# Attention scores in two half arrays: one maximum and one exponential over two PSUM banks

## The diff under test

The 16 heads are split into two sides of 8. Queries and keys of side 0 stand on partitions 0 to 63 and those of side 1 on partitions 64 to 127. Of the nine part products six are kept (48 rows), and with 8 rows for the maxima a side contracts 56 rows for the maxima products and 64 for the scores. Each score product becomes a pair, one for each side, into two banks of PSUM. One VectorE maximum reads both banks, and one ScalarE exponential reads both banks, so both psM and psS, of two banks as before, hold one result at a time instead of two in turn. The one-hot rows for the causal mask and the five key copies go; on the diagonal the mask is now added by a pair of products of its own ahead of the scores, and in the maxima by four products of 64 rows instead of one of 128. The DMAs that lay out the queries are 12 a quarter of half the heads (9 before), those for the maxima 6 a tile (3 before), and the copy of the keys goes. The orders of all engines are new, with 304 items M (608 before) and 288 items S (576 before). The diff, cut to its core:

```diff
-QC = 32
-NR = P // QC
+NR = 4
 HR = H // NR
-NV = 1 + NR
+SIDES = 2
+HS = H // SIDES
+SIDE = P // SIDES
+QS = P // SIDES
+NS = P // QS
 BANK = 512
 BT = BANK // P
 HALF = T // 2
 HT = HALF // P
 QUARTER = T // 4
 PARTS = 3
-ROW_MAX = PARTS * PARTS * D
-ROW_MASK = 96
+
+
+
+BLOCKS = [(0, 0), (0, 1), (1, 0), (0, 2), (2, 0), (1, 1)]
+
+ROW_MAX = (len(BLOCKS) + 1) * D
 MASKED = -1e30
-TWO_ONES = float(np.array([0x3F803F80], np.uint32).view(np.float32)[0])
...
         if lo:
-            pieces += [(i, [h], 0, lo) for h in range(H)]
+            pieces += [(i, [h], 0, lo) for h in range(HS)]
         n = BANK // (hi - lo)
-        pieces += [(i, list(range(h, h + n)), lo, hi) for h in range(0, H, n)]
+        pieces += [(i, list(range(h, h + n)), lo, hi) for h in range(0, HS, n)]
...
-NQ = NR * NSTEP
+NQ = NS * NSTEP
...
-    st["C"] += [("c_const", 0, 0), ("c_zero", 0, 0), ("c_zero", 0, 1), ("c_ones", 0, 0), ("c_mask", 0, 0), ("c_vx", 0, 0)]
-    st["C"] += [("c_eye", 0, k) for k in range(4)] + [("c_ones", 0, 1), ("c_mask", 0, 1)]
+    st["C"] += [("c_const", 0, 0), ("c_zero", 0, 0), ("c_zero", 0, 1), ("c_kp", 0, 0), ("c_vx", 0, 0), ("c_mask", 0, 0)]
...
-            st["S"] += [("S", b, (n, r)) for r in range(NR)]
+            st["S"] += [("S", b, (n, r)) for r in range(NS)]
...
 ORDER = {
     "PE": """
-        AAKAKAKAAKMMMMMMTMMMAMMKMMMMMSMSMSMSMMVMMTMAMMAMMKMMTMMMMMMSMSMSMSMSMSVMMSSMSMSVTMMSSMSMSVMMSSMAMMSS
...
+        AKAAKAKAAMKMMTMMAMKMTSMASMAVMKMMMMSMTSMSVMSAMVKMSAMSASMVSKMSVTMSMVMMASMASMASMVSMSVMSMSVMTSMAVMAMAMMS
...
-        mk = sb("mk", [QC, NV, P], BF16)
+        tri2 = sb("tri2", [P, P], BF16)
+        identb2 = sb("identb2", [P, P], BF16)
...
-        kp = sb("kp", [P, HT, PARTS, PARTS, D], BF16)
-
-
-        QT = sb("QT", [P, H, T], BF16)
-        KT = sb("KT", [P, 2, NV, T], BF16)
+        kp = sb("kp", [P, HT, P], BF16)
+
+
+        QT = sb("QT", [P, HS, T], BF16)
+        KT = sb("KT", [P, 2, T], BF16)
...
-        f_room = KT[:, B % 2, :, :].rearrange("p v t -> p (v t)").bitcast(F32).rearrange("p (n t) -> p n t", t=P)
+        f_room = sb("f_room", [P, 9 * NF, P])
...
-        NQR = PARTS * PARTS * 16
+        NQR = SIDES * len(BLOCKS) * 16
+        N_MAX_ROWS = SIDES * PARTS * 16
+        N_CONST = 8
+
+        def side(k, n=SIDE):
+
+            return slice(SIDE * k, SIDE * k + n)
...
-            def c_mask(b, par, used):
-
-                sp.wait_ge(s["const_p"], after(13))
-                for v in range(NV):
-                    sp.dma_start(KT[ROW_MASK:P, par, v, :].rearrange("p (i k) -> p i k", k=P),
-                                 mk[:, v, :].unsqueeze(1).to_broadcast([QC, NT, P])).then_inc(s["const_m"], 16)
+            def c_mask(b, _, used):
+
+                sp.wait_ge(s["const_p"], after(N_CONST))
+                for dst, src in ((tri2, tri), (identb2, identb)):
+                    for k in range(SIDES):
+                        sp.dma_start(dst[side(k), :], src[side(1 - k), :]).then_inc(s["const_m"], 16)
...
-                for a in range(PARTS):
-                    for k in range(PARTS):
-                        row = (PARTS * a + k) * D
-                        sp.dma_start(QT[row:row + D, :, t], q_scr[c, a].rearrange("(h j) t -> j h t", j=D)[:, :, t0:t0 + QUARTER]
+                for k in range(SIDES):
+                    for block, (a, _) in enumerate(BLOCKS):
+                        row = SIDE * k + D * block
+                        sp.dma_start(QT[row:row + D, :, t], q_scr[c, a, side(k)].rearrange("(h j) t -> j h t", j=D)[:, :, t0:t0 + QUARTER]
                                      ).then_inc(s[f"q_rows{g}"], 16)
...
-            def a_kv_send(u, _, used):
-                b, i0, n = A_UNITS[u]
-                sp.wait_ge(s[f"KT_done{u % 2}"], after(16 * (u // 2)))
-                sp.sem_inc(s["passed"], 1)
-                sp.wait_ge(s["K0_done"], after(u + 1))
-                t = slice(P * i0, P * (i0 + n))
-                sp.dma_start(KT[0:ROW_MAX, b % 2, 1:NV, t],
-                             KT[0:ROW_MAX, b % 2, 0, t].unsqueeze(1).to_broadcast([ROW_MAX, NV - 1, P * n])
-                             ).then_inc(s[f"KT_done{u % 2}"], 16)
...
-                    sp.dma_start(QT[ROW_MAX + a:ROW_MAX + a + 1, :, P * i:P * (i + 1)],
-                                 nmp[:, i % 2, a, :]).then_inc(s[f"nm_rows{i % 2}"], 16)
+                for k in range(SIDES):
+                    for a in range(PARTS):
+                        row = SIDE * k + ROW_MAX + a
+                        sp.dma_start(QT[row:row + 1, :, P * i:P * (i + 1)],
+                                     nmp[HS * k:HS * (k + 1), i % 2, a, :]).then_inc(s[f"nm_rows{i % 2}"], 16)
...
+                blocks = kp[:, 0:nt, :].rearrange("p i (k d) -> p i k d", d=D)
+
+                part = [blocks[:, :, 0::2, :], blocks[:, :, 1::4, :], blocks[:, :, 3::8, :]]
+
+                def times(t, n):
+                    return t[:, 0:nt, :].unsqueeze(2).to_broadcast([P, nt, n, D])
...
-                nc.scalar.activation(pT[:, n % SLOTS, :, QC * r:QC * (r + 1)], psS[:, r % 2, :].rearrange("p (h t) -> p h t", h=H),
+                act.wait_ge(s["s_ps"], after(NQ * b + NS * n + r + 1))
+                nc.scalar.activation(pT[:, n % SLOTS, :, QS * r:QS * (r + 1)], psS[:, :, :].rearrange("p k (h t) -> p (k h) t", t=QS),
...
-                pe.wait_ge(s["m_max"], after(NPIECE * b + n - 1))
-                ps = psM[:, n % 2, 0:len(heads) * (hi - lo)].rearrange("p (h k) -> p h k", h=len(heads))
+                if b == 0 and n == 0:
+                    pe.wait_ge(s["const_m"], after(2 * SIDES * 16))
+                pe.wait_ge(s["m_max"], after(NPIECE * b + n))
+                w = hi - lo
+                ps = [psM[:, k, 0:len(heads) * w].rearrange("p (h k) -> p h k", h=len(heads)) for k in range(SIDES)]
                 diagonal = hi > P * i
                 if diagonal:
-                    mm(ps[:, :, hi - lo - P:hi - lo], identb[:, :],
-                       tri[:, :].unsqueeze(1).to_broadcast([P, len(heads), P]), start=True, stop=False,
-                       skip_group_check=True)
+
+                    for one, rows in ((identb, tri), (identb2, tri2)):
+                        for k in range(SIDES):
+                            mm(ps[k][:, :, w - P:w], one[side(k), :], rows[side(k), :].unsqueeze(1).to_broadcast([SIDE, len(heads), P]),
+                               start=one is identb, stop=False, skip_group_check=True)
                 for j, h in enumerate(heads):
-                    m = mm(ps[:, j, :], QT[0:ROW_MAX, h, P * i:P * (i + 1)], KT[0:ROW_MAX, b % 2, 0, lo:hi], start=not diagonal,
-                           stop=True, skip_group_check=diagonal)
+                    for k in range(SIDES):
+                        m = mm(ps[k][:, j, :], QT[side(k, ROW_MAX), h, P * i:P * (i + 1)], KT[side(k, ROW_MAX), b % 2, lo:hi],
+                               start=not diagonal, stop=True, skip_group_check=diagonal)
                 m.then_inc(s["m_ps"], 1)
...
-                    if n == 0 and b < 2:
-                        pe.wait_ge(s["const_m"], after(16 * NV * (b + 1)))
-                        pe.wait_ge(s["const_v"], after(9))
-                    if kt == 0 and i == A_UNITS[A_OF[b, i]][1]:
-                        u = A_OF[b, i]
-                        pe.wait_ge(s[f"KT_done{u % 2}"], after(16 * (u // 2 + 1)))
                     if kt == 0:
-                        pe.wait_ge(s[f"nm_rows{i % 2}"], after(48 * (NT // 2 * b + i // 2 + 1)))
-                pe.wait_ge(s["exp_done"], after(NQ * b + NR * n + r - 1))
-                t0 = P * i + QC * r
-                v = 1 + r if kt == i else 0
-                mm(psS[:, r % 2, :].rearrange("p (h t) -> p h t", h=H), KT[:, b % 2, v, P * kt:P * (kt + 1)],
-                   QT[:, :, t0:t0 + QC], start=True, stop=True).then_inc(s["s_ps"], 1)
+                        pe.wait_ge(s[f"nm_rows{i % 2}"], after(N_MAX_ROWS * (NT // 2 * b + i // 2 + 1)))
+                pe.wait_ge(s["exp_done"], after(NQ * b + NS * n + r))
+                t0 = P * i + QS * r
+                out = [psS[:, k, :].rearrange("p (h t) -> p h t", h=HS) for k in range(SIDES)]
+                if kt == i:
+
+                    for k in range(SIDES):
+                        mm(out[k], (tri if r == k else tri2)[side(k), :], identb[side(k), side(k)].unsqueeze(1).to_broadcast([SIDE, HS, QS]),
+                           start=True, stop=False)
+                for k in range(SIDES):
+                    m = mm(out[k], KT[side(k), b % 2, P * kt:P * (kt + 1)], QT[side(k), :, t0:t0 + QS], start=kt < i, stop=True)
+                m.then_inc(s["s_ps"], 1)
 
             def values(b, n, used):
                 i, kt = STEPS[n]
...
                     pe.wait_ge(s["vx_done"], after(A_OF[b, i] + 1))
                 if kt == 0:
                     pe.wait_ge(s["o_evac"], after(NT * b + i))
-                pe.wait_ge(s["exp_done"], after(NQ * b + NR * (n + 1)))
```

(69 more changed lines are left out.)

74 lines of the change are left out of this document (15 added, 59 removed).

## The computation

```python
def attention(x):                                 # x: (4, 1024, 128), already normalized
    q = (x @ Wq + bq).reshape(4, 1024, 16, 8)
    k = (x @ Wk + bk)[:, :, None, :]              # one key head for all 16
    v = (x @ Wv + bv)[:, :, None, :]
    q, k = rope(q), rope(k)
    att = einsum('bthd,bThd->bhtT', q, k) / sqrt(8)
    att = softmax(where(causal, -inf, att), axis=-1)
    out = einsum('bhtT,bThd->bthd', att, v).reshape(4, 1024, 128)
    return out @ Wo + bo

def layer(x):
    x = x + layernorm(attention(layernorm(x)))
    return x + layernorm(moe(layernorm(x)))       # top 2 of 8 experts, and a shared one
```

## The kernel as it stood

| what | value |
|---|---|
| time, median of 3 runs | 740.33 us |
| profiled execution, its own time | 738.8 us |
| span of the profile | 737.0 us |
| TensorE busy | 673.0 us (91%), 3994 products |
| VectorE busy | 570.0 us (77%), 1325 instructions |
| ScalarE busy | 447.6 us (61%), 881 instructions |
| GpSimd busy | 255.5 us (35%) |
| mean granted TensorE clock | 0.983 |

### One profiled run, no edit

One profiled execution on the slowest core, in us unless ns is written; L12 is line 12 of the kernel. 1 busy time (PEld: TensorE's weight loads), 2 busy tenths in 40 slices (PEclk: granted clock), 3 DMA queues, 4 the chain that ended last, 5 costly groups with the idle time before them and its releaser, 6 DMA issues. The chain is left out here.

```text
span 737.0 us, 12428 instructions
## 1 busy us (share of the span) xinstructions
PE 673.0 (91%) x3994; PEld 317.2 (43%) x3994; DVE 570.0 (77%) x1325; ACT 447.6 (61%) x881; POOL 255.5 (35%) x446
## 2 busy tenths in 40 slices
PE   3488999999999898999999899999999999999974
PEld 1142333334543344544543354545444434444554
DVE  7468788989777586888878778888777887856875
ACT  1222766777567484676567577566665786858631
POOL 2534132416211324351611342723612315323721
PEclk9999999999999998999999999999999999999997
DMA  8466404133005145024005236005321032012020
GB/s 204 117 108 76 74 14 112 43 48 133 8 11 80 47 69 180 17 53 152 21 2 74 40 52 183 16 21 174 46 34 46 19 109 79 6 47 104 16 80 12
DMA packets 59220, 50.22 MB, mean 68 GB/s; under 512 B 12069, under 2 KB 55827, under 8 KB 58131
## 3 DMA queue, kind: packets, MB, share of 16 engines
q1 hardware_dynamic: 59155, 49.42, 28.9%
HBM read 38.16 MB, written 7.84 MB: 62 GB/s over the span
## 5 line engine op out<-in xcount | busy, mean ns | idle before, releaser
L1153 DVE TENSOR_REDUCE nmx<-psM 128x1 f32<-128x512 f32 (+3 forms) x608 | 377.0, 657 | 84.6 <-PE psM L882 66.9
L756 ACT ACTIVATE pT<-psS 128x512 f32<-128x512 f32 x576 | 317.6, 596 | 155.2 <-PE psS L906 148.9
L882 PE MATMUL psM<-KT,QT 72*128 72x512 bf16 (+3 forms) x768 | 215.8, 339 | 4.0 <-DVE nmx L1153 2.0
L906 PE MATMUL psS<-QT,KT 128*128 128x512 bf16 x576 | 193.4, 386 | 3.4 <-ACT pT L756 1.6
L917 PE MATMUL psO<-pT,vx 128*32 128x512 f32 x1152 | 149.1, 603 | 0.4 <-ACT pT L756 0.4
L671 POOL TENSOR_TENSOR hb<-hb,cb 128x512 f32<-128x512 f32 x63 | 79.1, 1270 | 112.0 <-DVEq L1256 88.3
L882 PEld LDWEIGHTS psM<-KT,QT 72*128 72x128 bf16 x768 | 72.3, 101 | 99.7 <-DVE nmx L1153 64.6
L878 PE MATMUL psM<-tri,identb 128*128 128x128 bf16 (+2 forms) x352 | 90.1, 256 | 4.9 <-DVE nmx L1153 3.3
L906 PEld LDWEIGHTS psS<-QT,KT 128*128 128x128 bf16 x576 | 56.3, 99 | 64.2 <-ACT pT L756 35.6
L962 PEld LDWEIGHTS psY<-w,hb 128*128 128x128 f32 x480 | 70.0, 197 | 12.9 <-issue 3.3
L962 PE MATMUL psY<-w,hb 128*128 128x128 f32 x480 | 72.0, 281 | 2.9 <-POOL hb L671 2.2
(11 more groups left out here) (194 smaller groups left out, 568.9 us busy)
## 6 DMA issues: line engine op xcount, KB each, us to landing
cb<-c_scr SPq DMA_DIRECT2D x7, 2304.0 KB, 9.1
QT<-q_scr SPq DMA_DIRECT2D x144, 64.0 KB
q_scr<-qp SPq DMA_DIRECT2D x8, 384.0 KB, 3.1
KT<-KT SPq DMA_DIRECT2D x8, 288.0 KB
o_scr<-osb SPq DMA_DIRECT2D x120, 18.0 KB
xt<-x SPq DMA_DIRECT2D x8, 256.0 KB, 3.1
xr<-x SPq DMA_DIRECT2D x7, 256.0 KB, 3.2
oT<-o_scr SPq DMA_DIRECT2D x7, 256.0 KB, 3.5
```

The source lines that it names most:

```text
L756: nc.scalar.activation(pT[:, n % SLOTS, :, QC * r:QC * (r + 1)], psS[:, r % 2, :].rearrange("p (h t) -> p h t", h=H), ACT.Exp, scale=float ...
L882: m = mm(ps[:, j, :], QT[0:ROW_MAX, h, P * i:P * (i + 1)], KT[0:ROW_MAX, b % 2, 0, lo:hi], start=not diagonal, stop=True, skip_group_check ...
L906: mm(psS[:, r % 2, :].rearrange("p (h t) -> p h t", h=H), KT[:, b % 2, v, P * kt:P * (kt + 1)], QT[:, :, t0:t0 + QC], start=True, stop=Tru ...
L1153: v.tensor_reduce(cut[:, heads[0]:heads[-1] + 1], psM[:, n % 2, 0:len(heads) * (hi - lo)].rearrange("p (h k) -> p h k", h=len(heads)), AX. ...
```

## A guess before measuring

The prediction took VectorE's work to set the pace: 532 us busy, 80 us of waits before the maxima and 75 us of other waits sum to 687 us. It forecast 688 us, range 655 to 727.

## On the chip

Slower: a run takes 6.8% more time than it did.

The changed kernel takes 790.15 us (median of 4 runs, 787.55 to 791.27), the kernel before 740.61 us beside it. The ratio is 1.0677, with an interval of 1.0627 to 1.0727: the change makes the kernel 50 us slower.

The account below looks back on a forecast made before the run.

Parts of the forecast that it names:

- waits of 80 us before the maxima: VectorE before its score maxima: about 80 us of waits (65 plus 15) take the place of 84.6 us.
- TensorE and ScalarE no limit: TensorE should have room, as two products on separate rows should run together; ScalarE is not the limit.
- the costs of the instructions: VectorE maxima over 1024 and 768 elements: 1,215 and about 950 ns, 25 us less in all; ScalarE exponentials: about 1,020 ns.
- 13 us of copies and fills: VectorE: the constants lose about 13 us of copies and fills.
- Two products on separate rows: TensorE: two should run together, as four value products of 32 columns do (1.06 us for eight).
- 0.5 us on each of the 129 maxima: VectorE maxima directly after a maximum: about 0.5 us from product start to maximum with the way back, 65 us in all.
- the other 176: Maxima with other VectorE work in front (175 in the prediction): it hides most of the wait, leaving say 15 us.
- the 0.43 us of the prediction: Time from a product's start to its maximum, read in the kernel before (555.87 to 556.30 us).
- ScalarE as no limit: ScalarE goes from 576 exponentials of 596 ns to 288 of about 1,020 ns and is not the limit.
- its slow case: In-order TensorE: halves don't overlap, products wait for exponential and maximum; 304 rounds more often 2.0 than 1.7 us, near 755 us.
- The other waits of VectorE: VectorE waits other than those before the maxima: about 82 us, to stay near 75 us.
- Eight value products in 1.06 us: TensorE: value products of 32 columns, read as four running together, eight taking 1.06 us; taken as a sign of room.

## Afterwards

### Why the prediction was wrong

**The outcome.** 688 us was forecast, 50 us faster; the kernel got 50 us slower, 790.15 us against 740.61 (ratio 1.0677).

**The main cause.** The prediction held that waits of 80 us before the maxima would replace the 84.6 us before the change, with TensorE and ScalarE no limit. But the change binds the two banks of the maxima into one buffer, and the two of the scores into another, so TensorE can't compute a result while the one before it is read. TensorE takes its items in the order of its list: a product that waits for VectorE holds up the scores behind it, and one that waits for ScalarE holds up the maxima behind it. With the order and the lengths of all instructions kept, a second buffer given back to both brought the time from 790.15 to 746.89 us (ratio 1.0124). Given back to the maxima alone the ratio stayed at 1.0632, to the scores alone at 1.0594. So each buffer alone bought under 1%, the two together 5.5 points of the 6.8. In the run with the maxima's buffer alone TensorE's idle time before maxima products fell from 65.0 to 2.9 us and that before score products rose from 34.0 to 66.6: the wait only moved to the next item. One limit of this evidence: to have banks for it, these runs computed one side of a pair, or the sum of both, in one product instead of two, and read its bank twice. A product took as long as a pair did (400 ns for scores, 397 in the pairs), and in the runs with one buffer the same halving of products went with less than 1%. From the other side, the kernel before with nothing changed but that its banks were given back in pairs took 996 us; its order was made for alternate banks, so this shows the direction of the effect, not the size that it had in the change.

**What was right: the costs of the instructions.** A maximum over two banks was put at 1,215 ns and took 1,225; an exponential at 1,020 and took 1,023; VectorE's busy time at 532 us and was 533.6. In that, 13 us of copies and fills were to go, with a row for 5.8 us of them; VectorE's work other than maxima fell by 14.6 us (193.0 to 178.4). Two products on separate rows did run side by side: their starts lie 4 ns apart, and the pair takes 0.39 us as one does. The Trainium skill, in "TensorE: Matmul & The Clock Gate", Part 3 on packing small matmuls, states starts about 4 ns apart for products in separate row groups; the trace agrees.

**The step that failed: 80 us of waits before the maxima.** They were 153.3 us. The prediction put 0.5 us on each of the 129 maxima that directly follow another. Undisturbed that is right: in one stretch a maximum ends at 93.88 us, its successor's products start at 93.93 and the maximum at 94.36. But the 128 such places that the trace has add up to 98 us, not 65, and the other 176 stood 55 us, not 15. Two things show in the 98. In 35 of the 128 places the next product came over 0.2 us after the maximum's end, 20 us in all, and what TensorE ran just ahead of it was a product of the experts (20 places), with the values (9) or of the scores (6). And 84 of the 128 lie on the diagonal, where the mask products go ahead: at 2.4 GHz their maximum came 0.57 us after the first product, against 0.44 us off the diagonal, from where the 0.43 us of the prediction was read. The sum treated the maxima as a chain of their own with TensorE always at hand, and its price was that of an item without a mask.

**The second failed step: ScalarE as no limit.** As an engine it wasn't one (54% busy). But its exponentials got the same single buffer, and their waits enter TensorE's list. Of the 304 rounds the prediction priced the VectorE half and none of the ScalarE half; it had the coupling only as its slow case, at 755 us. The other waits of VectorE, put at 75 us, were 103 us.

**A step left out: the price of the layout.** With the half rows, their masks and their DMAs, but single banks, alternate buffers and the old order, the kernel took 751.92 us, 2.0% over before (1.5 to 2.5%). The sum had nothing for it. Which part of the layout costs it was not tried, and this 2% and the 5.5 points of the buffers need not add, as they were measured in different orders.

**A misread row.** Eight value products in 1.06 us were taken for two items; they are one, as each float32 product stands there as two instructions (1,152 for 144 items of four). The stretch holds eight of them either way, so this changed no term of the sum.

**What it was not: the clock, in the main.** The granted clock fell from 0.983 to 0.936. But the run with both buffers back had the low clock too (0.932, 103 us at 1.2 GHz against 104) and was 43 us faster; in its last three batches it was at 1.2 GHz for longer than the changed kernel (34 us against 24) and still 23 us faster. Spare products that cut the time at 1.2 GHz from 104 to 45 us left the kernel at 790.72 us; as they are work too, some 27 us by estimate, the clock's share of the loss is not shown, least of all in the first batch, which has 61 of the 104 us.

**What stays open.** Even with both buffers back the long instructions were 1.2% slower than the kernel before, though VectorE was busy for 42 us less (528.1 us against 570.0). Value products then stood 32.3 us, for exponentials of 1.02 us that come in twos; whether another order would win that back was not tried. Nor is it shown why the second batch lost nothing (168.0 us, 168.5 in the kernel before) while the first lost 30.1 us and the fourth 26.9.

### What to carry to other kernels

Before binding two banks under one instruction, count the buffers that are left: the binding saved VectorE 22 us on the maxima (377.0 to 355.2 us), which is little against engines that can no longer run ahead of each other. Price every consumer's round trip on the engine that they share in order, all of them together: a wait taken away at one of two places turns up at the other, so an experiment that frees only one proves nothing against the cause. The Trainium skill, in "TensorEngine Tiling (Array Packing)", Gotcha 1 on PSUM pressure, warns that row tiles write to different banks and so raise the pressure on PSUM; here the pressure showed as lost alternate buffers, and giving them back was worth 43 us.

### What the runs showed of the hardware

The two runs with a second buffer for both differ in the rows of their products (56 and 64 against 128) and in the scale of the exponential, not in order, count or waits. With few rows the granted clock was 0.821, TensorE ran at 1.2 GHz for 299 us of the span, and the kernel took 831 us; with 128 rows it was 0.932, 103 us, and 747 us. Even the fastest execution with few rows, 815.88 us at 0.835, took 69 us more. That products with fewer rows and the same length go with a lower clock was not expected. Rows and data were not varied apart from each other, and few rows in the maxima alone didn't do it: with single products of 56 rows for the maxima and pairs for the scores the clock was 0.934.
